# Attention stacks of q and k as two rounded parts in 48 rows, two heads to a column

## The edit

The stacks hold two FP32r parts (products hi·hi, hi·lo, lo·hi) in 48 rows in place of six products of three bfloat16 parts in 96. An even head lies in partitions 0 to 47 and its odd neighbour in 64 to 111 of the same column; maxima and scores go by pairs of such heads. GpSimd makes both parts of z and of q and k; ScalarE only copies them out of PSUM. Minus the maximum is split by VectorE ahead of the transposition, on [128, 4, heads] elements, and ScalarE copies the rows. The buffers that the change moves are left out below.

```diff
-QPARTS = [0, 0, 1, 0, 1, 2]
-KPARTS = [0, 1, 0, 2, 1, 0]
-ST = 6 * HD
+QPARTS = [0, 0, 1]
+KPARTS = [0, 1, 0]
+ST = 3 * HD
+ROWS = ST + 2
+SLOT = P // 2
+PAIRS = NH // 2
...
+SPLIT_MAX_AT = (17, 16)
...
-    parts_d = nc.dram_tensor("parts_d", [3, 4 * C, S], BF16).ap()
+    parts_d = nc.dram_tensor("parts_d", [2, 4 * C, S], F32).ap()
...
+        zT = sb("zT", [C, 2, S], F32)
         zT_hi = sb("zT_hi", [C, 2, S], F32R)
         zT_lo = sb("zT_lo", [C, 2, S], F32R)
-        x_room, rest_room = sb("x", [P, 4 * S], F32), sb("rest", [P, 4 * S], F32)
+        x_room = sb("x", [P, 4 * S], F32)
         x = x_room[0:C, :].rearrange("p (c n) -> p c n", c=4)
-        rest = rest_room[0:C, :].rearrange("p (c n) -> p c n", c=4)
-        part = [sb(f"part{r}", [C, 4, S], BF16) for r in range(3)]
+        part = [sb(f"part{r}", [C, 4, S], F32R) for r in range(2)]
+        spare = sb("spare", [P, 2 * S], F32)
...
+        mparts = [sb(f"mparts{k}", [P, NT, 2, hi - lo], F32R) for k, (lo, hi) in enumerate(LOTS)]
+        mrow = [sb(f"mrow{k}", [2 * (hi - lo), S], F32R) for k, (lo, hi) in enumerate(LOTS)]
...
+        aT = over("aT", [C, 2, S], F32, places["c0"])
+
+        q_even = sb("q_even", [P, PAIRS, S], F32R)
+        k_even = sb("k_even", [P, PAIRS, S], F32R)
+        q_odd = over("q_odd", [P, PAIRS, S], F32R, places["wide"] + 16 * S * 4)
+        k_odd = over("k_odd", [P, PAIRS, S], F32R, places["wide"] + (16 + PAIRS) * S * 4)
+        E = wide[:, 0:16 * S].rearrange("p (u i j n) -> p u i j n", u=2, i=2, j=4)
+        qs, ks = [q_even, q_odd], [k_even, k_odd]
...
             def load_stacks(n, par, g, part_no):
 
                 wait_apart(sp, d_pt[part_no], 16 * n + 16, passed)
                 wait(sp, t_qk, STEPS * (n - 2) + 8 * (g + 1))
                 for which, parts, stack in ((0, QPARTS, qs[par]), (1, KPARTS, ks[par])):
-                    for r in range(6):
+                    rows = parts_d[part_no, which * D + 64 * g:which * D + 64 * (g + 1), :].rearrange(
+                        "(j e d) t -> e d j t", e=2, d=HD)
+                    for r in range(3):
                         if parts[r] == part_no:
-                            rows = parts_d[part_no, which * D + 64 * g:which * D + 64 * (g + 1), :]
-                            sp.dma_start(stack[HD * r:HD * (r + 1), 4 * g:4 * g + 4, :],
-                                         rows.rearrange("(h d) t -> d h t", d=HD)).then_inc(d_st[g], 16)
+                            for e in range(2):
+                                sp.dma_start(stack[SLOT * e + HD * r:SLOT * e + HD * (r + 1), 2 * g:2 * g + 2, :].bitcast(F32),
+                                             rows[e]).then_inc(d_st[g], 16)
 
             def load_max(n, par, lot):
                 lo, hi = LOTS[lot]
-                sp.wait_ge(v_m, 2 * n + lot + 1)
+                per = (hi - lo) // 2
+                sp.wait_ge(a_m, 2 * n + lot + 1)
                 wait(sp, t_qk, STEPS * (n - 1))
                 for r in range(2):
-                    sp.dma_start(qs[par][ST + r:ST + r + 1, lo:hi, :], mrow[lot][:, r, :]).then_inc(d_m[lot], 16)
+                    for e in range(2):
+                        sp.dma_start(qs[par][SLOT * e + ST + r:SLOT * e + ST + r + 1, lo // 2:hi // 2, :].bitcast(F32),
+                                     mrow[lot][(2 * r + e) * per:(2 * r + e + 1) * per, :].bitcast(F32)
+                                     ).then_inc(d_m[lot], 16)
...
-                    for r in (1, 2):
-                        store_part(b + 2, r)
-                    for r in (1, 2):
-                        load_stacks(b + 2, par, 0, r)
+                    store_part(b + 2, 1)
+                    load_stacks(b + 2, par, 0, 1)
                 if not first:
...
-            for r in range(3):
+            for r in range(2):
                 store_part(0, r)
+            sp.wait_ge(g_ones, 4)
             for g in range(3):
-                for r in range(3):
+                for r in range(2):
                     load_stacks(0, 0, g, r)
             store_h0(1)
             load_x(2)
-            for r in range(3):
+            for r in range(2):
                 store_part(1, r)
+            sp.wait_ge(g_ones, 6)
...
+            def z_split(n):
+                for c in range(2):
+                    wait_apart(pool, a_zt, 2 * n + c + 1, passed)
+                    if c == 0:
+                        wait_apart(pool, t_pr, 4 * n, passed)
+                    pool.tensor_copy(zT_hi[:, c, :], zT[:, c, :]).then_inc(p_zh, 1)
+                    pool.wait_ge(p_zh, 2 * n + c + 1)
+                    pool.tensor_tensor(zT_lo[:, c, :], zT[:, c, :], zT_hi[:, c, :].bitcast(F32),
+                                       ALU.subtract).then_inc(p_zl, 1)
...
             def split(n):
 
                 for w in range(2):
-                    pool.wait_ge(a_hi, 4 * n + 2 * w + 2)
-                    wait(pool, v_mid, 2 * n)
-                    pool.tensor_tensor(rest[:, 2 * w:2 * w + 2, :], x[:, 2 * w:2 * w + 2, :],
-                                       part[0][:, 2 * w:2 * w + 2, :], ALU.subtract).then_inc(p_rest, 1)
-                for w in range(2):
-                    pool.wait_ge(v_mid, 2 * n + w + 1)
-                    wait(pool, d_pt[2], 16 * n)
-                    pool.tensor_tensor(part[2][:, 2 * w:2 * w + 2, :], rest[:, 2 * w:2 * w + 2, :],
-                                       part[1][:, 2 * w:2 * w + 2, :], ALU.subtract).then_inc(p_lo, 1)
-
-
-            pool.memset(ks[0][ST:ROWS, :, :], 1.0).then_inc(g_ones, 1)
+                    wait_apart(pool, a_x, 4 * n + 2 * w + 2, passed)
+                    wait_apart(pool, d_pt[0], 16 * n, passed)
+                    pool.tensor_copy(part[0][:, 2 * w:2 * w + 2, :], x[:, 2 * w:2 * w + 2, :]).then_inc(p_hi, 1)
+                    pool.wait_ge(p_hi, 2 * n + w + 1)
+                    wait(pool, d_pt[1], 16 * n)
+                    pool.tensor_tensor(part[1][:, 2 * w:2 * w + 2, :], x[:, 2 * w:2 * w + 2, :],
+                                       part[0][:, 2 * w:2 * w + 2, :].bitcast(F32), ALU.subtract).then_inc(p_lo, 1)
+
+            def ones(stack, done):
+
+                for e in range(2):
+                    pool.memset(stack[SLOT * e + P // 4:SLOT * (e + 1), :, :].bitcast(F32), 1.0).then_inc(g_ones, 1)
+                pool.wait_ge(g_ones, done)
+
+            ones(ks[0], 2)
             for k in range(2):
-                pool.wait_ge(g_ones, 1 + k)
                 pool.memset(kaug[k][:, :, :, HD:2 * HD], 1.0).then_inc(g_ones, 1)
-            pool.wait_ge(g_ones, 3)
-            for n in range(2):
-                norm(n)
-                split(n)
+            pool.wait_ge(g_ones, 4)
+            norm(0)
+            z_split(0)
+            split(0)
             for k in range(4):
                 pool.wait_ge(d_lnx[k], 64)
-            pool.wait_ge(p_lo, 4)
-            pool.memset(ks[1][ST:ROWS, :, :], 1.0).then_inc(g_ones, 1)
-            pool.wait_ge(g_ones, 4)
+            pool.wait_ge(p_lo, 2)
+            ones(ks[1], 6)
+            norm(1)
+            z_split(1)
+            split(1)
...
-            def zh_copy(n, c, bank=7):
+            def zt_copy(n, c, bank=7):
                 act.wait_ge(t_zt, 2 * n + c + 1)
-                wait(act, t_pr, 4 * n)
-                act.copy(zT_hi[:, c, :], ps[0:C, bank, :]).then_inc(a_zh, 1)
+                wait(act, p_zl, 2 * n)
+                act.copy(zT[:, c, :], ps[0:C, bank, :]).then_inc(a_zt, 1)
 
             def x_copy(n, c, bank=7):
                 act.wait_ge(t_pr, 4 * n + c + 1)
                 if c == 0:
-                    wait(act, p_rest, 2 * n)
+                    wait(act, p_lo, 2 * n)
                     wait(act, t_kt, 2 * n)
-                    wait(act, d_pt[0], 16 * n)
                 act.copy(x[:, c, :], ps[0:C, bank, :]).then_inc(a_x, 1)
-                act.wait_ge(a_x, 4 * n + c + 1)
-                act.copy(part[0][:, c, :], x[:, c, :]).then_inc(a_hi, 1)
+
+            def m_copy(n, lot):
+                act.wait_ge(t_mt, 2 * n + lot + 1)
+                wait(act, d_m[lot], 64 * n)
+                act.copy(mrow[lot][:, :], mb[0:2 * (LOTS[lot][1] - LOTS[lot][0]), :]).then_inc(a_m, 1)
...
-                act.activation(E[:, u % 2, s % 4, :, :], ps[:, 2 * (s % 2):2 * (s % 2) + 2, :], ACT.Exp,
+                act.activation(E[:, u % 2, s % 4 // 2, s % 2 * 2:s % 2 * 2 + 2, :], ps[:, 2 * (s % 2):2 * (s % 2) + 2, :], ACT.Exp,
...
+                        if s == LATE_MAX_AT:
+                            m_copy(b, 1)
...
+                    if s == EARLY_MAX_AT and not last:
+                        m_copy(b + 1, 0)
...
-            def z_low(n, c, bank=7):
-                dve.wait_ge(a_zh, 2 * n + c + 1)
-                dve.tensor_tensor(zT_lo[:, c, :], ps[0:C, bank, :], zT_hi[:, c, :].bitcast(F32),
-                                  ALU.subtract).then_inc(v_zl, 1)
-
-            def middle(n, w):
```

(132 more changed lines are left out.)

## The computation

```python
def _L0_attn_ref(x, w_qkv, w_out):          # x: layer norm of h, 16 x 512 x 192
    qkv = x @ w_qkv
    q, k, v = jnp.split(qkv, 3, axis=2)
    q = q.reshape(B, S, H, D)               # H = 12, D = 16
    k = k.reshape(B, S, H, D)
    attn_score = jnp.einsum('binh,bjnh->bijn', q, k) * scale
    attn_weight = jax.nn.softmax(attn_score, axis=2)
    out = jnp.einsum('bijn,bjnh->binh', attn_weight, k)
    return out.reshape(B, S, W) @ w_out

h = _L0_tok_ref(x, ...)
h = h + _L0_attn_ref(_layernorm(h), w_qkv, w_out)
h = h + _L0_ffn_ref(_layernorm(h), ...)
```

## Baseline

| | |
|---|---|
| time, median of 3 runs | 1332.11 us (1331.16 to 1334.7) |
| profiled execution | 1333.7 us, span 1332.0 us |
| busy over the span: PE, PEld, DVE, ACT, POOL | 89%, 50%, 70%, 54%, 32% |
| busy from 630 to 730 us: PE, PEld, DVE, ACT, POOL | 96.14, 43.01, 77.66, 63.17, 19.55 us of 100 |
| granted TensorE clock there | 1.00 of full speed |
| DMA over the span | 113.58 MB, mean 85 GB/s |

### One profiled run, no edit

One profiled execution on the slowest core, in us unless ns is written; L12 is line 12 of the kernel. 1 busy time (PEld: TensorE's weight loads), 2 busy tenths in 40 slices (PEclk: granted clock), 3 DMA queues, 4 the chain that ended last, 5 costly groups with the idle time before them and its releaser, 6 DMA issues. The chain is left out here.

```text
span 1332.0 us, 21491 instructions
## 1 busy us (share of the span) xinstructions
PE 1186.9 (89%) x6516; PEld 668.2 (50%) x6516; DVE 930.3 (70%) x1917; ACT 723.9 (54%) x991; POOL 432.7 (32%) x375
## 2 busy tenths in 40 slices
PE   2668557999999999999999999999999879999998
PEld 1667421434444344444444444444433368888888
DVE  3444768887877777677778787777775157777763
ACT  0444210666666566566566666666666654444552
POOL 6871424212112022021120211202201047777774
PEclk9998655999999999899999999999999989999999
DMA  6224243132242332413314224133132022222211
GB/s 166 69 65 147 90 118 107 39 117 74 79 122 59 98 102 64 120 50 93 112 55 119 82 70 128 53 98 108 49 96 90 13 83 72 71 71 71 89 66 36
DMA packets 96340, 113.58 MB, mean 85 GB/s; under 512 B 14321, under 2 KB 82640, under 8 KB 96272
## 3 DMA queue, kind: packets, MB, share of 16 engines
q1 hardware_dynamic: 93200, 106.53, 26.7%
q0 software_dynamic: 3072, 6.30, 1.8%
HBM read 66.37 MB, written 44.04 MB: 83 GB/s over the span
## 5 line engine op out<-in xcount | busy, mean ns | idle before, releaser
L941 DVE TENSOR_REDUCE mx<-ps 128x1 f32<-128x512 f32 x768 | 514.5, 687 | 162.8 <-PE ps L1066 146.7
L842 ACT ACTIVATE wide<-ps 128x1024 f32<-128x1024 f32 x384 | 382.6, 1025 | 85.8 <-PE ps L1083 82.8
L1096 PE MATMUL ps<-wide,kaug 128*32 128x512 f32 x1536 | 204.6, 608 | 1.1 <-ACT wide L842 1.1
L758 POOL TENSOR_TENSOR rest<-x,part 96x1024 f32<-96x1024 f32 x32 | 68.3, 2133 | 300.2 <-ACT part L823 300.2
L1066 PE MATMUL ps<-k_even,q_even 96*128 96x512 bf16 x384 | 156.7, 413 | 8.8 <-DVE mx L941 8.5
L1066 PE MATMUL ps<-wide 96*128 96x512 bf16 x384 | 148.4, 388 | 11.6 <-DVE mx L941 10.9
L1328 ACT ACTIVATE wide<-ps,b 128x512 f32<-128x512 f32 x96 | 67.8, 706 | 113.4 <-PE ps L1390 106.0
L750 POOL TENSOR_TENSOR rstd<-ve,half 128x2 f32<-128x2 f32 x32 | 24.0, 751 | 322.5 <-DVE ve L915 322.4
L1390 PE MATMUL ps<-zc,w0c 128*128 128x512 f32 x480 | 119.1, 401 | 6.5 <-PEq L1263 3.7
L1300 POOL TENSOR_TENSOR act_lo<-wide,act_hi 128x512 fp32r<-128x512 f32 x96 | 120.9, 1295 | 0.0
L1400 PE MATMUL ps<-w1c,act_hi 128*128 128x384 f32 x384 | 112.8, 362 | 8.9 <-DVE h L1357 5.2
(11 more groups left out here) (147 smaller groups left out, 1764.7 us busy)
## 6 DMA issues: line engine op xcount, KB each, us to landing
parts_d<-part SPq DMA_DIRECT2D x48, 384.0 KB, 3.4
wide<-parts_d SPq DMA_DIRECT2D x288, 64.0 KB, 2.4
q_even<-parts_d SPq DMA_DIRECT2D x144, 64.0 KB, 2.6
k_even<-parts_d SPq DMA_DIRECT2D x144, 64.0 KB, 2.6
lnx_d<-wide SPq DMA_DIRECT2D x16, 384.0 KB, 5.2
h_d<-h SPq DMA_DIRECT2D x16, 384.0 KB, 2.4
y_d<-z_or_y SPq DMA_DIRECT2D x16, 384.0 KB, 2.7
lnxb<-lnx_d SPq DMA_DIRECT2D x16, 383.2 KB, 3.9
```

Source lines behind the costliest of these rows:

```text
L758: pool.tensor_tensor(rest[:, 2 * w:2 * w + 2, :], x[:, 2 * w:2 * w + 2, :], part[0][:, 2 * w:2 * w + 2, :], ALU.subtract).then_inc(p_rest, 1)
L842: act.activation(E[:, u % 2, s % 4, :, :], ps[:, 2 * (s % 2):2 * (s % 2) + 2, :], ACT.Exp, scale=SCALE).then_inc(a_exp, 1)
L941: dve.tensor_reduce(mx[:, k % NT, k // NT:k // NT + 1], ps[:, 4 + k % 2, :], AX_X, ALU.max).then_inc(v_mx, 1)
L1096: last = pe.matmul(ps[32 * j:32 * j + 32, 6, :], kaug[par][:, t, 4 * (u // 2) + j, :], E[:, u % 2, j, i, :], start=(t == 0), stop=(t == NT ...
```

## Expected

TensorE's stream was taken to bound the attention stage; 4.3 + 4 - 1.5 - 1.3 = 5.5 us a sequence, times fifteen, saves 82 us, a longer start takes back 4, giving 1254 us, range 1205 to 1318.

## Timing with the edit

Run time went up by 19.2%.

The changed kernel takes 1591.49 us (median of 4 runs, 1581.27 to 1595.16) against 1332.61 us: ratio 1.1923, 95% interval 1.188 to 1.1966. The forecast was 1254 us with a range of 1205 to 1318.

The account below looks back on a forecast made before the run.

Parts of the forecast that it names:

- Row halves overlap: Attention stage, TensorE: score matmuls of neighbouring heads in separate row halves overlap, a pair taking 0.25 us against 0.43 us.
- 4.3 us for pairs: Attention stage, TensorE: saving per sequence expected from twenty-four overlapping score pairs.
- 4 us for maxima: Attention stage, TensorE: some 4 us a sequence saved on maximum matmuls, half their stream saved at most.
- the forecast gain of 5.5 us a sequence: Attention stage: net saving per sequence, 4.3 + 4 - 1.5 - 1.3 us, times fifteen sequences, 82 us.
- The z wait takes 1.5 us a sequence: Projection in the attention stage: waiting for GpSimd's slower split of z gives back about 1.5 us a sequence.
- VectorE loses about 4.7 us a sequence net: Attention stage: VectorE's 41 us a sequence loses about 5.5 us of operations and gains some 0.8 us.
- 1.3 us of gaps: Attention stage: VectorE comes near the period; its chain with TensorE opens new gaps, costing 1.3 us a sequence.
- GpSimd has room: Attention stage: GpSimd pays 2.1 us for 96x1024 elements and has room for the rest of its added work.
- The start did not grow by 4 us: Start of the kernel, before the attention stage: a longer start was to take back 4 us.
- The way to "slower" that was named: Attention stage: no row-half overlap, nothing saved on TensorE, 1.5 us z wait in fifteen sequences, 1355 us; slower had chance 0.12.

## Review

### Why the prediction was wrong

The main cause of the slowdown by 259 us is that TensorE, which bounds the attention stage, runs much of it at 1.2 in place of 2.4 GHz: granted clock 0.79 there after, 0.99 before. It takes two parts of the change together: score matmuls of half the array's height among full-height ones, and the wait for GpSimd's split of z. With z given back to ScalarE and VectorE the kernel took 1436 us, so the new scores alone cost 104 us, and its sequences ran at clock 1.00 from about 430 us on with one exception. The z split put alone into the kernel before took 1371 us, 39 us more. The other 116 us come only where both are there. At full clock a sequence takes 58.2 us with z back, against 53.4 before; the z wait adds about 1.4 (57.0 against 55.6 us, both at clock 1.00, in two kernels whose score matmuls span 66 rows). That makes about 59.6 us, and it took 71.6: the clock accounts for some 12 of the 18 us that each sequence lost. This split is worked out; the effect of each part was run.

How the wait and the clock hang together is shown in part. At 614.71 us TensorE had waited 1.88 us for z; the clock fell right behind that and stayed low for 10 us. But a stage clock of 0.79 over 1091 us means some 460 us at 1.2 GHz (an estimate), and four long stretches hold some 210 of them, near 434 to 496, 529 to 574, 727 to 790 and 823 to 868 us. Each began 11 to 31 us before its sequence's wait for z. The third, whose wait came at 758.45 us, began right behind a wait for VectorE's split of the maximum:

```profile
726.95 0.60 PE L1089 MATMUL ps<-ident,mparts 128*8 128x128 f32 x4 [0.70 <-DVE mparts L974]
```

```profile
718.00:726.00 8.00, 7.37 (x43) 3.19 (x43) 5.70 (x11) 4.29 (x6) 0.00 (x0) 1.00 0.60 187
726.00:758.00 32.00, 30.54 (x98) 13.30 (x97) 13.33 (x31) 13.02 (x18) 4.72 (x6) 0.53 0.25 70
758.00:790.00 32.00, 31.55 (x89) 12.46 (x93) 12.27 (x22) 9.44 (x12) 7.16 (x5) 0.51 0.08 24
```

With z given back that wait is still there, 0.52 to 0.55 us long, and from about 430 us on there are no such stretches. So the z split is needed for them, but no run shows how it works on a stretch that began before its wait.

- "Row halves overlap": right. A pair takes 0.34 us in place of 0.43 to 0.44 before the next matmul, and with both heads of a pair read from the same half, so that nothing overlaps, the kernel took 1753 in place of 1591 us, and 1620 in place of 1436 with z back. At clock 1.00 the overlap is worth 62.9 - 58.2 = 4.7 us a sequence. The forecast had 8.3: 4.3 us for pairs, and 4 us for maxima, a bound taken as a value. Pairs were to take 0.25 us and took 0.34.
- The step that failed first is a term that was put at nothing: the price of setting 48-row matmuls among full-height ones. A maximum matmul (a score matmul made to take row maxima) and three projection matmuls take 1.30 us with 48 rows, 0.93 us before the change and 0.94 us with 66 rows. Widening the short matmuls to 66 rows, with no overlap in either kernel, took the time from 1620 to 1388 us, 7.8 us a sequence at clock 1.00. So half height costs more (7.8) than its overlap gives back (4.7), before the clock has fallen at all: the forecast gain of 5.5 us a sequence was a loss of 4.8 at clock 1.00 even without the z wait. The Trainium skill, TensorEngine Tiling (Array Packing), Key Properties, says "Changing tiling mode (not just tile) drains the TensorE". The trace agrees as far as it goes: with 48 rows and no overlap the weight load at the border starts only with its own matmul (617.41 and 617.84 us), with 66 rows it runs ahead (651.03 and 651.27 us). That the engine drains is not itself a row.
- "The z wait takes 1.5 us a sequence": about right as a wait, wrong as a price. In the stage TensorE's matmuls waited 22.9 us for it, 1.6 us in each of fourteen sequences, and before the change not at all. (The 0.58 us that the forecast read as the projection's wait were the weight load's; its matmul had waited 0.09 us.) The forecast priced idle time of the bounding engine at its length and put the clock at nothing. The same split cost 39 us among 96-row scores, 44 among 66-row ones and 156 among half-height ones.
- "VectorE loses about 4.7 us a sequence net": about right, 625.1 to 570.7 us busy in the stage, 3.6 us for each of fifteen sequences; VectorE was off the path, so it was worth nothing. Nor did VectorE come near its limit, for which the forecast had put down 1.3 us of gaps; it stood waiting for TensorE's scores.
- "GpSimd has room": right, 16% busy in the stage.
- The start did not grow by 4 us: first scores at 226.5 against 230.1 us.
- The way to "slower" that was named, no overlap plus the wait at its length, 1355 us, held neither the cost of half height nor the clock. The chance of 0.12 for slower rested on it.

Open: about 1.7 us a sequence at full clock between the 66-row kernel and the one before. Some 1.3 of it is an estimate from the timelines: the maximum matmul behind each of the twelve groups of value matmuls in a sequence holds TensorE 0.42 to 0.43 us before the next group in place of 0.32, or 0.33 in place of 0.22 before others. FP32r weight loads take 0.19 us against 0.10 us in bfloat16, but they, the row copies on ScalarE and the new order of pairs were not run alone. Nor is it shown why the clock also fell where no z wait is near, such as 668 to 680 us in the changed kernel.

### What to carry to other kernels

Before packing small contractions into halves of the array, look at what runs between them. Here a lone half-height matmul among the projection's full-height ones paid 0.36 us for the round trip, while one between two groups of value matmuls paid nothing (1.42 us from one maximum to the next with 48 rows as with 66). A wait added to the engine that bounds a stage can cost more than its own length: look in the windows at whether the granted clock holds, before the wait as well as behind it. When two parts of a change meet on one engine, run each alone, since 39 us of one part became 156 us beside the other.

### What was not expected of the hardware

- The z split on GpSimd, with 27 to 30 us of matmul waits in all, leaves the clock of a sequence at 0.94 to 1.00 with 96-row scores, at 0.92 to 1.00 with 66 rows and at 0.71 to 0.92 with half-height ones.
- Half-height matmuls that don't overlap lose clock even without the z wait: sequences of 62.3 us at clock 1.00 and of 92.5 us at 0.63 stand side by side in one run.
- 66 rows and 96 rows are alike: a matmul of 512 columns adds 0.23 us in both, and 48 rows among their like are no cheaper (0.24 us).
